# Late query tiles with norms read from PSUM, routing spread over units with scatters choice by choice, and one sigmoid unit ahead of the sparse loop

### Which function is being tuned?

```python
B, S, QD = 4, 512, 256                     # 2048 tokens
x = layernorm(hidden)
# linear attention, 32 heads of 64
q, k, v = relu(x @ Wq), relu(x @ Wk), x @ Wv
kv  = einsum('bhsd,bhse->bhde', k, v)
qkv = einsum('bhsd,bhde->bhse', q, kv)
out = qkv / clip(einsum('bhsd,bhd->bhs', q, k.sum(axis=2)), 1e-6)
attn = out @ Wo + bo
# grouped attention (16 query heads, 4 key heads of 128, causal), then the experts
x2 = x + softmax_attention(rmsnorm(x, ln1_w)) @ wo
xn = rmsnorm(x2, ln2_w)
probs = softmax(xn @ gate_w.T)             # 32 experts
_, sel = top_k(probs + bias_e, 4)
rw = take(probs, sel) / max(sum, 1e-12)
moe = sum over the 4 chosen of rw * ((silu(xn @ weg[e]) * (xn @ weu[e])) @ wed[e])
shared = (silu(xn @ wsg) * (xn @ wsu)) @ wsd
result = hidden + attn + x2 + moe + shared
```

### What does the change do?

Four things change. (1) In each unit of the linear attention the four q tiles are all computed after xk, with ks between the first and the second; the product of q and the key sum for the norms takes q from PSUM, with the relu in the same instruction, and a q bank is free when that product is done. (2) The transposes of the gate weights move behind the first unit's k; the four `place` steps and the later routing steps are spread over units 3 to 7. (3) Scatters go choice by choice (all 16 token tiles for the first choice, then for the second, ...), the first 12 at the end of unit 3 and 13 in each unit after it; for each the token rows are loaded again, into one of four buffers. (4) One small Silu is run on ScalarE ahead of the sparse loop.

```diff
     def pe(self, slot, u=0):
         return {
-            (0, "S"): [("rx", 0), ("rx", 1), ("rx", 2), ("rx", 3), ("gw", 0)],
+            (0, "S"): [("rx", 0), ("rx", 1), ("rx", 2), ("rx", 3)],
+            (0, "B"): [("gw", 0)],
...
-            (4, "D"): [("tn", 0)],
+            (6, "D"): [("tn", 0)],
...
-        def rows_back(t):
-            if t >= TB:
-                sp.wait_ge(self.scattered[t % TB], 16 * TOPK * (t // TB))
-            sp.dma_start(self.rowld[:, t % TB, :], kept[:, t, :]).then_inc(self.row_in[t % TB], 16)
-
-        for t in range(8):
-            rows_back(t)
+        def rows_back(n):
+            if n >= TB:
+                sp.wait_ge(self.scattered[n % TB], 16 * (n // TB))
+            sp.dma_start(self.rowld[n % TB], kept[:, n % NT, :]).then_inc(self.row_in[n % TB], 16)
+
+        sp.wait_ge(self.step, self.PREFIXES)
+        for n in range(24):
+            rows_back(n)
         load(8)
         load(9)
-        for t in range(8, NT):
-            rows_back(t)
+        for n in range(24, NT * TOPK):
+            rows_back(n)
...
+        SOME, PER = 12, 13
+        start = 0 if u < B else SOME + PER * (u - B) + t
+        stop = {True: start + 1, False: SOME + PER * (u - B + 1)}[t < TB - 1] if u >= B else SOME * ((u, t) == (B - 1, TB - 1))
+        for n in range(start, stop):
+            t, c = n % NT, n // NT
+            if t == 0:
+                pool.wait_ge(self.step, self.PLACES + 4 * (c + 1))
+            pool.wait_ge(self.row_in[n % TB], 16 * (n // TB + 1))
+            at = self.kernel.slot_i[:, t * TOPK + c:t * TOPK + c + 1]
+            g.indirect_dma_start(self.kernel.xs, bass.IndirectOffsetOnAxis(ap=at, axis=0), self.rowld[n % TB], None).then_inc(self.scattered[n % TB], 16)
...
         elif at == (3, "E"):
             place(0)
+        elif at == (4, "A"):
             place(1)
-        elif at == (3, "F"):
+        elif at == (4, "E"):
             place(2)
+        elif at == (5, "A"):
             place(3)
...
             return ((side.pe("S") if u == first else []) + [("kv", u - 1)] * late + [("k", u)] + side.pe("A", u)
-                    + [("qt", u - 1)] * late + side.pe("B", u) + [("q", u, 0), ("q", u, 1)] + [("m", u - 1)] * late + side.pe("C", u)
-                    + [("xk", u), ("q", u, 2), ("q", u, 3)] + side.pe("D", u) + [("ks", u)] + side.pe("E", u) + [("o", u - 1)] * late + side.pe("F", u))
+                    + [("qt", u - 1)] * late + side.pe("B", u) + [("m", u - 1)] * late + side.pe("C", u)
+                    + [("xk", u)] + side.pe("D", u) + [("q", u, 0), ("ks", u), ("q", u, 1), ("q", u, 2), ("q", u, 3)] + side.pe("E", u) + [("o", u - 1)] * late + side.pe("F", u))
...
+            if kind == "q":
+                return sig.norm_done, 4 * TB * u + 4 * i + 1
...
-                    nc.vector.tensor_tensor(qk[:, :], q[:, t, :], ksum[:, :], ALU.mult).then_inc(sig.norm_done, 1)
+                    nc.vector.scalar_tensor_tensor(qk[:, :], tile("q", u, t), 0.0, ksum[:, :], ALU.max, ALU.mult).then_inc(sig.norm_done, 1)
...
                 act.wait_ge(cleared_last, 1)
+
+                nc.scalar.activation(first_silu[:, :], fetched[:, U - 1, 0:1], ACT.Silu)
                 with act.Fori(0, STEPS // U) as it:
```

More of the change, by code:

```diff
@@ L150 @@
     parts = {"rx": 2, "row": 2}
-    CHOSEN, SLOTS, TILES = 13, 39, 43
+    CHOSEN, PREFIXES, PLACES = 13, 22, 24
     def __init__(self, kernel, mem, m):
@@ L165, in __init__ @@
         self.more = R[:, 3072:3072 + E * (T // XT)].rearrange("p (e n) -> p e n", e=E)
-        self.rowld = R[:, 2048:3072].rearrange("p (s d) -> p s d", d=QD)
+        self.rowld = [R[:, at:at + QD] for at in (2048, 2304, 3072, 3328)]
         self.chosen = m[0][:, 0:2, :].rearrange("p a b -> p (a b)")
@@ L230, in sync @@
         load(7)
-        sp.wait_ge(self.step, self.SLOTS)
         for i in range(2):
             sp.wait_ge(self.row_out[i], 16 * B)
-        def rows_back(t):
-            if t >= TB:
-                sp.wait_ge(self.scattered[t % TB], 16 * TOPK * (t // TB))
-            sp.dma_start(self.rowld[:, t % TB, :], kept[:, t, :]).then_inc(self.row_in[t % TB], 16)
-        for t in range(8):
-            rows_back(t)
+        def rows_back(n):
[5 more added lines that the diff above has]
+            rows_back(n)
         load(8)
         load(9)
-        for t in range(8, NT):
-            rows_back(t)
+        for n in range(24, NT * TOPK):
+            rows_back(n)
     def split_rows(self, engine, v, b, sem, at):
@@ L284, in pool @@
             g.memset(self.keep_t[:, :, 0:1], 0.0).then_inc(self.const, 1)
[L285 to L293, removed]
+        SOME, PER = 12, 13
[8 more added lines that the diff above has]
+            g.indirect_dma_start(self.kernel.xs, bass.IndirectOffsetOnAxis(ap=at, axis=0), self.rowld[n % TB], None).then_inc(self.scattered[n % TB], 16)
     def pool_end(self, pool):
         for i in range(TB):
-            pool.wait_ge(self.scattered[i], 16 * TOPK * (NT // TB))
+            pool.wait_ge(self.scattered[i], 16 * NT)
     def squares(self, act, b):
@@ L334, in act @@
             self.squares(act, 3)
+        elif at == (0, "A"):
+            self.kernel.rsqrt(act, None, self.ve[:, :], self.sd[:, :], None, None, self.act_done, self.dve_done, 1)
+        elif at == (0, "B"):
             act.wait_ge(self.gw_ps, 1)
             nc.scalar.activation(self.gw[:, :, :], self.tile("gw", 0)[:, 0:C * E].rearrange("p (c e) -> p c e", c=C), ACT.Copy).then_inc(self.gw_done, 1)
-            act.wait_ge(self.vec_in, 96)
             nc.scalar.activation(self.triR[:, :], self.tri, ACT.Copy).then_inc(self.rounded, 1)
-        elif at == (0, "A"):
-            self.kernel.rsqrt(act, None, self.ve[:, :], self.sd[:, :], None, None, self.act_done, self.dve_done, 1)
         elif at == (0, "D"):
@@ L478, in dve @@
             place(0)
+        elif at == (4, "A"):
             place(1)
-        elif at == (3, "F"):
+        elif at == (4, "E"):
             place(2)
+        elif at == (5, "A"):
             place(3)
-            assert self.count == self.SLOTS + 1
-        elif at == (4, "B"):
+            assert self.count == self.PLACES + 4 * TOPK
+        elif at == (5, "E"):
             then(v.tensor_scalar(self.past[:, :], self.last_e[:, :], float(OWN), self.tile_number[:, 0:1], ALU.add, ALU.is_le))
@@ L489, in dve @@
             then(v.tensor_scalar(self.tile_of[:, :], self.tile_of[:, :], float(E - 1), self.own[:, 0:1], ALU.min, ALU.add))
-            assert self.count == self.TILES + 1
-        elif at == (4, "C"):
+        elif at == (6, "A"):
             then(v.tensor_tensor(a2, a1, prob, ALU.mult))
@@ L497, in dve @@
             then(v.tensor_tensor(prob, prob, per_token(self.c4[:, :]), ALU.mult))
-        elif at == (4, "E"):
+        elif at == (6, "E"):
             dve.wait_ge(self.tile_ps, 1)
@@ L501, in dve @@
             share(0)
-        elif at == (4, "F"):
+        elif at == (6, "F"):
             share(1)
-        elif at == (5, "C"):
+        elif at == (7, "A"):
             share(2)
-        elif at == (5, "E"):
+        elif at == (7, "E"):
             share(3)
@@ L560, in matmuls @@
         elif kind == "tn":
-            pe.wait_ge(self.step, self.TILES + 1)
+            pe.wait_ge(self.step, self.PLACES + 4 * TOPK + 4)
             self.banks.claim(pe, ("tn", 0, 0))
@@ L895, in freed @@
             kind, u, i = key
-            per = {"k": (sig.k_lo, TB), "kv": (sig.kv_lo, 1), "qt": (sig.qs_lo, PAIRS), "q": (sig.q_done, TB), "m": (sig.m_lo, 2),
+            per = {"k": (sig.k_lo, TB), "kv": (sig.kv_lo, 1), "qt": (sig.qs_lo, PAIRS), "q": (sig.norm_done, 4 * TB), "m": (sig.m_lo, 2),
                    "xk": (sig.xk_lo, C), "ks": (sig.ksum_done, 1), "o": (sig.o_added, C)}
+            if kind == "q":
+                return sig.norm_done, 4 * TB * u + 4 * i + 1
             return (per[kind][0], per[kind][1] * u + i + 1) if kind in per else side.freed(key)
@@ L1020, in _ @@
                     side.act(act, u, "B")
-                    relu_q(u, 0)
-                    relu_q(u, 1)
                     if u > first:
@@ L1028, in _ @@
                         nc.scalar.activation(xk[0][:, c, :], tile("xk", u, c), ACT.Copy).then_inc(sig.xk_hi, 1)
-                    relu_q(u, 2)
-                    relu_q(u, 3)
                     for n in weights_at(u, "D"):
@@ L1033, in _ @@
                     side.act(act, u, "D")
+                    relu_q(u, 0)
                     wait(act, sig.ks_ps, 1, u, 1)
@@ L1037, in _ @@
                     nc.scalar.activation(ksum[:, :], tile("ks", u), ACT.Copy).then_inc(sig.ksum_done, 1)
+                    for t in range(1, TB):
+                        relu_q(u, t)
                     side.act(act, u, "E")
@@ L1759, in sparse_experts @@
         silu, mid = (sb(mem, f"ex_{n}", [P, V, XT], F32) for n in ("silu", "mid"))
+        first_silu = sb(mem, "ex_first_silu", [P, 1], F32)
```

### What does the profiler show before the change?

The page is one execution under the profiler, slowest core; times in us unless marked ns, Lnnn a source line. Parts: engine busy times, 40 slices in busy tenths (PEclk is TensorE's granted clock), DMA queues, the critical chain, the costliest instruction groups (busy, mean ns, idle before and its releaser), DMA issues. The chain is left out here.

```text
span 1502.9 us, 25273 instructions
## 1 busy us (share of the span) xinstructions
PE 1312.3 (87%) x7593; PEld 1138.3 (76%) x7593; DVE 1115.6 (74%) x2302; ACT 848.8 (56%) x1900; POOL 666.3 (44%) x730
## 2 busy tenths in 40 slices
PE   3899989997999899959996899489999878988995
PEld 3788868886888688847785788388888867777884
DVE  7687878877888788836588875477777747877785
ACT  3677766776777677734442333188999933333331
POOL 2455555654555555521111366555555534433331
PEclk8899999999999999989998999789999988998997
DMA  5000000000696200031001132189999942231113
GB/s 173 19 15 1 1 26 15 1 2 19 263 339 192 72 1 1 1 123 57 28 1 42 35 111 97 60 289 312 310 311 311 310 155 89 67 95 50 50 53 122
DMA packets 102633, 158.54 MB, mean 105 GB/s; under 512 B 11232, under 2 KB 58752, under 8 KB 102528
## 3 DMA queue, kind: packets, MB, share of 16 engines
q1 hardware_dynamic: 94080, 138.37, 27.7%
q0 software_dynamic: 6144, 16.79, 3.5%
q10 hardware_dynamic: 2304, 2.10, 0.4%
HBM read 101.63 MB, written 68.55 MB: 113 GB/s over the span
## 5 line engine op out<-in xcount | busy, mean ns | idle before, releaser
L1402 POOL TENSOR_TENSOR gqa_prob<-gqa_prob,gqa_rinv 128x128 f32<-128x128 f32 (+3 forms) x260 | 213.6, 852 | 214.8 <-DVE gqa_rinv L1594 214.8
L959 POOL TENSOR_TENSOR lin_q<-lin_q,lin_rn 128x512 f32<-128x512 f32 x64 | 69.0, 1079 | 313.5 <-DVE lin_rn L1068 313.1
L1455 ACT ACTIVATE gqa_prob<-ps,gqa_nmax 128x128 f32<-128x128 f32 (+3 forms) x260 | 133.9, 528 | 67.6 <-DVE gqa_nmax L1566 67.6
L1395 POOL TENSOR_TENSOR gqa_t<-gqa_swap,sinr 128x512 f32<-128x512 f32 x80 | 103.9, 1300 | 74.2 <-ACT gqa_swap L1441 73.4
L1566 DVE CUSTOM_DVE_ANT_0 ps<-ps,mask 128x128 f32<-128x128 f32 (+3 forms) x260 | 119.4, 519 | 18.8 <-PE ps L114 18.5
L112 PE MATMUL ps<-lin_w_hi,xT_hi 128*128 128x512 f32 x256 | 109.2, 426 | 7.9 <-PEq L1798 5.5
L1847 POOL TENSOR_TENSOR ex_wd_lo<-ex_fetched,ex_wd_hi 128x256 fp32r<-128x256 f32 x76 | 67.9, 893 | 105.2 <-ACT ex_wd_hi L1867 105.2
L112 PE MATMUL ps<-gqa_k_hi,gqa_q_hi 128*128 128x128 f32 (+3 forms) x260 | 90.9, 350 | 24.0 <-DVE gqa_q_lo L1588 15.1
L112 PE MATMUL ps<-ex_x_hi,ex_wgu_hi 128*128 128x256 f32 x304 | 93.4, 307 | 17.2 <-DVE ex_x_lo L1887 17.2
L1604 DVE TENSOR_TENSOR gqa_pT_lo<-ps,gqa_pT_hi 128x512 fp32r<-128x512 f32 (+1 forms) x198 | 106.0, 586 | 0.3 <-ACT gqa_pT_hi L1465 0.3
L113 PE MATMUL ps<-lin_w_lo,xT_hi 128*128 128x512 f32 x256 | 105.8, 413 | 0.0
(11 more groups left out here) (287 smaller groups left out, 4412.0 us busy)
## 6 DMA issues: line engine op xcount, KB each, us to landing
ex_fetched<-expert_weights SPq DMA_DIRECT2D x79, 384.0 KB, 4.6
ex_rows<-expert_rows SPq DMA_DIRECT2D x80, 256.0 KB, 4.3
expert_out<-ex_y SPq DMA_DIRECT2D x76, 256.0 KB, 4.1
expert_rows<-cos_sin SPq DMA_DIRECT2D x36, 512.0 KB, 8.0
expert_weights<-in_weg SPq DMA_DIRECT2D x32, 128.0 KB, 2.8
expert_weights<-in_weu SPq DMA_DIRECT2D x32, 128.0 KB, 2.8
expert_weights<-in_wed SPq DMA_DIRECT2D x32, 128.0 KB, 2.9
x<-in_x SPq DMA_DIRECT2D x4, 512.0 KB, 5.5
```

Source lines behind the costliest of these rows:

```text
L959: nc.gpsimd.tensor_tensor(at, at, rn[:, t, :].unsqueeze(2).to_broadcast([P, GH, LIN_D]), ALU.mult).then_inc(sig.qn_done, 1)
L1395: nc.gpsimd.tensor_tensor(t2[:, r % 2, :], swap[:, r % 2, :], sinr[:, batch * S:(batch + 1) * S], ALU.mult).then_inc(t2_done.sem, 1)
L1402: last = nc.gpsimd.tensor_tensor(at, at, rinv[:, n % 2, i:i + 1].to_broadcast([P, (i + 1) * P]), ALU.mult)
L1455: nc.scalar.activation(prob[:, n % 2, off[i]:off[i + 1]], score(n, i), ACT.Exp, bias=nmax[:, n % 2, i:i + 1], scale=-1.0, accum_out=rsum[: ...
```

### How long did it take before?

| | before |
|---|---|
| measured, median of three | 1499.97 us |
| the profiled execution | 1504.94 us, span 1502.9 us |
| mean granted TensorE clock | 0.949 |
| PE busy | 1312.3 us (87%) |
| DVE busy | 1115.6 us (74%) |
| ACT busy | 848.8 us (56%) |
| POOL busy | 666.3 us (44%) |
| SPq and other DMA, read and written | 101.63 and 68.55 MB, 113 GB/s over the span |

### Did it help?

The kernel now needs 5.9% less time.

The kernel after takes 1411.09 us, the median of four runs (1409.43 to 1412.86), beside 1500.47 us for the kernel before: a ratio of 0.941, 95% interval 0.9383 to 0.9437.

What follows compares the result with a forecast made beforehand. With TensorE waiting on other engines in the linear attention, and TensorE and the DMA engines next to limit the expert loop, gains of 26 (half 0), 14 (half 1) and 12 (expert loop) sum to 52 us, giving 1448 us, range 1428 to 1470.

Steps and rivals of the forecast that it cites:

- two cuts made without a reason: Linear attention: 22 us taken of 30 in half 0's seven units, and 14 of 24.6 us of waits in half 1.
- a floor read from the DMA engines' busy share: Expert loop: DMA share 0.95 of an 11.85 us iteration is 11.2, so 12 us come off, not 48.8.
- The prediction had two of the four leave that unit: Half 0, unit 3: two of four router placements, 2.6 us each, leave it, where the waits are longest.
- the 9 us that the prediction gave it: Linear attention: with the key sum ahead of three q tiles, GpSimd's q is ready some 9 us before its transposes.
- Half 1 was forecast at 14 us: Half 1: 14 us gained of TensorE's 24.6 us of waits, 20.5 for GpSimd's q and 4.1 for kv.
- a new wait of 0.3 us a unit on the key sum: Half 1: the key sum now waits some 0.3 us a unit, the reason given for 14 of 24.6 us.
- Reading PSUM gives VectorE back 3.5 us a unit: Norm product: median 1565 ns from SBUF, 683 for the like operation on PSUM; four tiles save 3.5 us a unit.
- Half 0 was forecast at 26 us: Half 0: 22 us of 30 between kv copies, plus 7 of the gate's wait less 3 for the router's root.
- The prediction's floor for seven units: Half 0, kv of units 0 to 7: 28.2 us each and some 10 of routing matmuls make 207, against 237.6.
- 4 were forecast: Start of half 0: 7 us of the wait for the gate's transfers, less 3 for the router's root, now exposed.
- The expert loop was forecast at 12 us: Sparse loop: no table reloads in its 19 iterations, 48.8 us of ScalarE; TensorE and DMA limits leave 12 us.
- The way to slower: Scatters needing their own loads: 12 us round trips make 43 us units; with reloads staying too, 1520 us; slower 0.02.

### Why was the prediction wrong in size and right in direction?

The forecast was 1448 us; the kernel took 1411.09, below the range of 1428 to 1470. Each of the three gains forecast was there, and each was taken too small: half 0 with the hand-over behind it 42.1 us and not 26, half 1 with its end 30.9 and not 14, the expert loop 19.8 and not 12. The steps that failed are the terms of the sum: two cuts made without a reason in what TensorE's waits would give back, the clock in half 1 and the hand-over, which were put at nothing, and a floor read from the DMA engines' busy share.

**The main cause.** Half 1 and much of half 0 of the linear attention were held up because the key sum came after all four q tiles; VectorE's norms and GpSimd's scaling of q then ended later than TensorE's transposes wanted them. With the q tiles late and the norms read from PSUM, and nothing else of the change, the kernel took 1450.35 us instead of 1501.01: 50.7 of the 89.4 us. One Silu ahead of the expert loop, alone, took off another 24.4 us (1476.62). The remaining 14 us, a difference of these runs and not a run of their own, are the router's and the scatters'. The profiles of the whole change and of its linear part alone differ, outside the expert loop, by 4.0 us ahead of half 0's first kv copy (the gate's transfers), by 9.3 us in half 0's seven units and by 3.0 us at the hand-over to the experts, which also has a table load of 1.3 us less. The 9.3 us lie in the one unit that holds all four placements of the router, 37.8 us long instead of 28.6; putting these back into that unit of the kernel after made it 36.8 us and cost 7.6 in all (1418.69). The prediction had two of the four leave that unit; three do.

With the late q tiles TensorE found its transposes' input ready, but not by the 9 us that the prediction gave it: GpSimd's last scaling of a unit ended 3.5 us ahead of them in half 1 (1355.81 and 1359.33 us) and 1.3 us in half 0 (832.37 and 833.63).

**Half 1 was forecast at 14 us and gave 24.5 up to its last kv and 6.4 behind it.** The prediction took its size from TensorE's waits of 24.6 us and made them 14 for a new wait of 0.3 us a unit on the key sum. Eight units of 0.3 us are 2.4, which would leave 22; the other 8 us were taken off without a reason, and TensorE has no wait on the key sum there after. Its waits on GpSimd's q and on kv fell from 24.6 to 5.0 us. What was left out is the clock. Of the 30.9 us, 18.9 are TensorE's idle time and 12.0 its busy time for the same matmuls, at a granted clock of 0.97 instead of 0.94 up to the last kv and of 0.83 instead of 0.76 behind it; in the seven units between the first kv and the last it is 16.0 and 5.6 us. The 6.4 us at the end begin with the last unit's scaling of q, which had held the final transposes by 3.8 us (part of the 24.6) and no longer does. This is their row before:

```profile
1472.64 3.67 PE L1157 MATMUL ps<-ident,lin_q 128*128 128x128 f32 x16 [3.80 <-POOL lin_q L959]
```

These sizes are good to some 3 us: a second profile of the same half 1 before, with only the Silu added, gave 226.7 us for the seven units instead of 229.6.

**"Reading PSUM gives VectorE back 3.5 us a unit" failed.** It took the median of all 64 products, 1.57 us, for each of them. By half, before:

```profile
L1060 DVE TENSOR_TENSOR lin_qk<-lin_q,lin_ksum x32: 681/1568/1579, 698.1 to 947.3; 128x512 f32<-128x512 f32 x32
L1060 DVE TENSOR_TENSOR lin_qk<-lin_q,lin_ksum x32: 683/692/1571, 1236.5 to 1468.6; 128x512 f32<-128x512 f32 x32
```

In half 0, 24 of 32 products took 1.57 us and their sum fell from 43.2 to 22.1 us, 2.6 a unit. In half 1 only 9 of 32 did, about one a unit, and the sum fell from 30.0 to 22.1, 1.0 a unit. There more than half of this went elsewhere: with the product on PSUM, the maximum behind it ran longer beside GpSimd, 23.2 us for 32 instead of 18.8 (5.7 instead of 5.6 in half 0), and VectorE's busy time in seven units stayed at 180.74 us after 180.94. These are rows of one unit of half 1 in the kernel after, VectorE's and the GpSimd scaling beside them:

```profile
1349.25 0.69 DVE L1064 SCALAR_TENSOR_TENSOR lin_qk<-ps,lin_ksum 128x512 f32<-128x512 f32 x1
1349.98 0.69 DVE L1066 TENSOR_REDUCE lin_norm<-lin_qk 128x8 f32<-128x512 f32 x1
1350.70 1.68 DVE L1068 TENSOR_SCALAR lin_norm<-lin_norm 128x8 f32<-128x8 f32 x1
...
1351.29 1.05 POOL L964 TENSOR_TENSOR lin_q<-lin_q,lin_rn 128x512 f32<-128x512 f32 x1
```

The maximum over 8 elements a row takes 0.17 us elsewhere and 1.68 here, where it ends as GpSimd's scaling of q does. The kernel before had such maxima of 1.68 us in half 1 too; what the change lengthened are those ahead of them, from 0.51 to 1.10 us. The Trainium skill, "SBUF — State Buffer", section "SBUF: two separate sides", says that VectorE and GpSimd share one pair of ports as an exclusive lock, which VectorE wants in a two-port mode or, against a GpSimd operation that reads SBUF, with two SBUF inputs. The product agrees: 0.69 us with one input from PSUM, up to 1.57 with both in SBUF. With the product put back on SBUF and the late order kept, the seven units of half 1 took 208.3 us against 208.0, so there the order did it. In half 0, where VectorE also has the router and more of the products are slow, the same step cost 9.0 us, and 14.9 in the whole kernel (1425.97).

**Half 0 was forecast at 26 us and gave 42.1.** The prediction's floor for seven units, 28.2 us each and some 10 us of routing matmuls, was 207 in all, and 207.4 were measured. Its terms were a little off: of the last two units before only the last took 28.2 us (the one ahead of it 29.8), and after, four units took 28.5 each and the first three 7.8 more than that. The prediction took 22 of the 30 us between, without saying why not all; 30.2 came, a third of them through the clock (0.94 to 1.00). The start gave 1.4 us where 4 were forecast: the wait for the router's root rose to 7.8 us, not by the 3 us assumed. What was missing from the sum was the hand-over to the experts, 10.5 us. Before, GpSimd's last scatter was at 967.4 us, 22 after the last kv, behind q tiles scaled late and 13 scatters; after, it is at 926.2, 12.4 after that kv. The expert stage starts on GpSimd some 9.5 us behind it in both, 9.4 us before and 9.7 after:

```profile
967.39 0.96 POOL L293 DMA_INDIRECT expert_rows<-rt_area,slot_i  x1 [0.30 <-issue]
976.78 0.95 POOL L1839 MEMSET ex_wgu_hi<- 128x1024 f32 x1 [8.44 <-POOLq L724]
...
926.25 0.96 POOL L295 DMA_INDIRECT expert_rows<-rt_area,slot_i  x1 [0.84 <-DMA rt_area<-expert_rows]
935.96 0.95 POOL L1844 MEMSET ex_wgu_hi<- 128x1024 f32 x1 [8.75 <-POOLq L727]
```

The late q tiles with the norms from PSUM, alone, took 7.5 of the 10.5.

**The expert loop was forecast at 12 us and gave 19.8, alone 23.2.** The mechanism, two table loads in each of 19 iterations that one Silu ahead removes, was right: 38 loads became one. The Trainium skill, "ScalarE activation tables: per-element evaluation and per-set limits", section "Table sets in the compiler and the runtime", says that the compiler places the loads block by block; the trace agrees, with a load at the top of the loop's body in all 19 iterations before. With the Silu ahead the body holds no load at all, so what is loaded on entry counts as well. What failed was the limit that was put next, 0.95 of an 11.85 us iteration, 11.2, read from the DMA engines' busy share. With the Silu alone an iteration took 10.52 us at a share of 0.99 and 346 GB/s, where the loop had had 0.93 at 309. The share rose half as much as the rate, so it could not be scaled into a floor. TensorE, at 46.2 of 50 us before, would have given 10.9, closer though still too long: its busy time for the same loop fell from 203.2 to 195.4 us.

**The way to slower did not come.** It supposed that a scatter and its own load could take 12 us there and back under load. The landings after (the median in us stands last) add up to less than half of that, as before:

```profile
rt_area<-expert_rows SPq DMA_DIRECT2D x64, 128.0 KB, 2.1
expert_rows<-rt_area,slot_i POOLq DMA_INDIRECT x64, 2.6
```

A load slot did delay GpSimd at times (seven waits, 9.2 us, the longest 4.3), but between the units' scaling of q, where it had time: from the kv copy of unit 3 to that of unit 7, no two in a row lie more than 28.6 us apart.

### What carries over to other kernels?

Where one engine's last product gates another's next step, put the producer's first ingredient ahead of work that is independent of it: computing the q tiles late, with the key sum ahead of three of them and the norms from PSUM, took 50.7 us off with no matmul removed. Ask how often a slow case occurs before a median is multiplied: 1.57 us held for 24 of 32 products in one half and 9 of 32 in the other. Count the clock with the idle time: in half 0 a third of the gain was the same matmuls at a higher granted clock. The expert loop, whose body needs no table load once a Silu runs ahead of it, had reloaded tables in each of 19 iterations when it was entered after other functions; look for table loads with the loop's count before anything else, and don't turn a DMA busy share into a floor.

### What did the runs show of the hardware?

- A small VectorE operation (128x8, maximum) took 0.17 us alone and up to 1.70 us beside GpSimd's work on SBUF, before the change and after. Taking the big operation out of that overlap saved 7.9 us in half 1 and lengthened the small one by 4.4; in half 0 it saved 21.1 and lengthened the small one by 0.1.
- Two table loads of 1283 ns in an iteration cost 1.23 us of it, not 2.57. Most of the rest came out of ScalarE's idle time: 2.1 us of a 10.52 us iteration without the loads, 1.2 us of 11.75 with them (from 157.01 of 197.20 and 198.62 of 220.40 us busy).
- The DMA engines' busy share in a 50 us window reached 1.01 at 359 GB/s, after 0.95 at 310 had looked nearly full; in this loop the share did not tell how much was left.
- Units of linear attention took 28.5 us each when TensorE waited for nothing (799.71, 828.27, 856.79, 885.31 and 913.83 us are the starts of five kv copies in half 0); in half 1 four of seven did, two took 29.2 and the first, with its wait for GpSimd's q, 35.5.
